# Probabilities times values with the values stationary, in four 32-column strips, and the result turned back by two transposes

## The edit

In `values` the block of values with its ones (32 columns: 16 values of two heads, two ones, 14 zeros) becomes the stationary operand, and the probabilities of 64 queries move. One call makes 16 matmuls in place of 8, each into one of four strips of 32 partitions. The result has values on its partitions, so ACT copies it to `o_sb` (`keep_o`), PE turns it with two transposes (`turn_o`), and DVE divides with two instructions over 128 partitions in place of four over 64. Orders are changed: `turn_o` of tile 1 stands where `turn_attn` of tile 1 stood, `turn_attn` of tile 1 comes after `turn_front`, layer 1 goes ahead of `project_out`, `normalise_attn` of tile 1 moves to the next turn behind `shift` 2, and that of tile 0 behind `lo_ffn` 3.

```diff
--- before
+++ after
@@ -45,16 +45,15 @@
 FF = 512
 FM = FF // P
 FT = 2 * FM // 2
-VC = DH + 1
-OC = 2 * 2 * VC
+VC = 32
 EPS = 1e-5
 SCALE = float(DH) ** -0.5
 LAG = 4
 
 
 MISC = [
-    ("out_t1", 3, 1), ("front_t", 0, 0), ("wo", 3, 1), ("qk", 0, 0), ("pv0", 2, 1), ("v", 1, 0),
-    ("out_t0", 2, 1), ("xn2_t", 3, 0), ("y_t", 4, 1), ("pv1", 2, 0), ("y", 4, 1),
+    ("o_t1", 3, 1), ("front_t", 0, 0), ("out_t1", 3, 1), ("wo", 3, 1), ("qk", 0, 0), ("pv0", 2, 1), ("o_t0", 2, 0),
+    ("v", 1, 0), ("out_t0", 2, 1), ("xn2_t", 3, 0), ("y_t", 4, 1), ("pv1", 2, 0), ("y", 4, 1),
 ]
 
 STACKS = 3
@@ -112,7 +111,9 @@
 
         q_st = [sb(f"q_st{n}", [P, G, TILES, 4, SEQ], F32R) for n in range(STACKS)]
         k_st = [sb(f"k_st{n}", [P, G, 4, CH], F32R) for n in range(STACKS)]
-        v_bd = [sb(f"v_bd{n}", [P, NB, HP, 2 * VC]) for n in range(2)]
+
+        v_bd = [sb(f"v_bd{n}", [P, NB, HP, VC]) for n in range(2)]
+        o_sb = [sb(f"o_sb{n}", [P, 2, P]) for n in range(TILES)]
         row_max = [sb(f"row_max{n}", [P, UH]) for n in range(2)]
         shifted = [sb(f"shifted{n}", [P, UH * SEQ]) for n in range(2)]
         probs = [sb(f"probs{n}", [P, UH // 2, P]) for n in range(UNITS)]
@@ -190,8 +191,8 @@
 
         scores_made, max_made, shift_done, scores_turned, exp_done = (
             sem(n) for n in ("scores_made", "max_made", "shift_done", "scores_turned", "exp_done"))
-        pv_made, den_done, attn_turned, wo_made = (
-            sem(n) for n in ("pv_made", "den_done", "attn_turned", "wo_made"))
+        pv_made, o_turned, den_done, attn_turned, wo_made = (
+            sem(n) for n in ("pv_made", "o_turned", "den_done", "attn_turned", "wo_made"))
 
         st2_done, mv2_done, ve2_done, rs2_done, xn2_done = (
             sem(n) for n in ("st2_done", "mv2_done", "ve2_done", "rs2_done", "xn2_done"))
@@ -346,13 +347,19 @@
                 if p == 0:
                     kept(pe, "v", c)
                 o = misc(f"pv{p}", c)
-                for hp in range(HP):
-                    mm = pe.matmul(o[:, hp * OC:(hp + 1) * OC].rearrange("p (b c) -> p b c", b=2),
-                                   probs[2 * p + hp // 4][:, hp % 4, :], v_bd[c % 2][:, 2 * p:2 * p + 2, hp, :], start=True, stop=True)
+                for a in range(2):
+                    for b in range(2):
+                        for n in range(4):
+                            mm = pe.matmul(o[32 * n:32 * n + 32, (2 * a + b) * SEQ:(2 * a + b + 1) * SEQ], v_bd[c % 2][:, 2 * p + b, 4 * a + n, :],
+                                           probs[2 * p + a][:, n, b * SEQ:(b + 1) * SEQ], start=True, stop=True)
                 mm.then_inc(pv_made, 1)
 
+            def turn_o(c, p):
+                kept(pe, f"pv{p}", c)
+                turn(misc(f"o_t{p}", c), 0, o_sb[p]).then_inc(o_turned, 1)
+
             def turn_attn(c, p):
-                kept(pe, f"pv{p}", c)
+                kept(pe, f"o_t{p}", c)
                 o = misc(f"out_t{p}", c)
                 pe.transpose(o[:, 0:P], attn[p][:].rearrange("p a b d -> p (a b d)"), ident[:]).then_inc(attn_turned, 1)
 
@@ -449,15 +456,17 @@
                 if live(i - 2):
                     scores(i - 2, 2)
                 if live(i - 3):
-                    turn_attn(i - 3, 1)
+                    turn_o(i - 3, 1)
                 if live(i - 2):
                     turn_scores(i - 2, 1)
                 if live(i):
                     turn_front(i)
                 if live(i - 3):
+                    turn_attn(i - 3, 1)
+                if live(i - 4):
+                    layer1(i - 4, 2)
+                if live(i - 3):
                     project_out(i - 3)
-                if live(i - 4):
-                    layer1(i - 4, 2)
                 if live(i):
                     project_qk(i)
 
@@ -470,6 +479,8 @@
 
                 if i == 1:
                     keep_warm(16)
+                if live(i - 2):
+                    turn_o(i - 2, 0)
                 if live(i - 1):
                     scores(i - 1, 0)
                     project_v(i - 1)
@@ -529,8 +540,13 @@
                 src = misc_of("v")[:, 0:NB * SEQ].rearrange("p (b a d) -> p b a d", b=NB, d=DH)
                 for r in range(2):
                     rows = slice(r * SEQ, (r + 1) * SEQ)
-                    cp = act.copy(v_bd[c % 2][rows, :, :, r * VC:r * VC + DH], src[rows])
+                    cp = act.copy(v_bd[c % 2][rows, :, :, r * DH:(r + 1) * DH], src[rows])
                 cp.then_inc(free_misc("v"), 1)
+
+            def keep_o(c, p):
+                act.wait_ge(pv_made, TILES * c + p + 1)
+                wait(act, o_turned, TILES * (c - 1) + p + 1)
+                act.copy(o_sb[p][:].rearrange("p a q -> p (a q)"), misc_of(f"pv{p}")[:, 0:2 * P]).then_inc(free_misc(f"pv{p}"), 1)
 
             def keep_attn_t(c, p):
                 act.wait_ge(attn_turned, TILES * c + p + 1)
@@ -570,11 +586,13 @@
             for i in range(turns):
 
                 if live(i - 3):
-                    keep_attn_t(i - 3, 1)
+                    keep_o(i - 3, 1)
                 if live(i - 2):
                     exp(i - 2, 1)
                 if live(i):
                     keep_front(i)
+                if live(i - 3):
+                    keep_attn_t(i - 3, 1)
                 if live(i - 4):
                     hi_ffn(i - 4, 2)
                 if live(i):
@@ -582,6 +600,7 @@
 
                 if live(i - 2):
                     exp(i - 2, 2)
+                    keep_o(i - 2, 0)
                 if live(i - 4):
                     hi_ffn(i - 4, 3)
 
@@ -692,19 +711,13 @@
 
             def normalise_attn(c, p):
 
-                dve.wait_ge(pv_made, TILES * c + p + 1)
+                dve.wait_ge(o_turned, TILES * c + p + 1)
                 wait(dve, attn_turned, TILES * (c - 1) + p + 1)
-                o = misc_of(f"pv{p}")[:, 0:HP * OC].rearrange("p (a b r c) -> p b a r c", a=HP, b=2, r=2)
-                for b in range(2):
-                    rows = slice(b * SEQ, (b + 1) * SEQ)
-                    op = dve.reciprocal(inv_den[p][rows], o[rows, b, :, :, DH])
-                op.then_inc(den_done, 1)
+                o = misc_of(f"o_t{p}")[:, 0:HP * VC].rearrange("p (a c) -> p a c", a=HP)
+                dve.reciprocal(inv_den[p][:], o[:, :, 2 * DH:2 * DH + 2]).then_inc(den_done, 1)
                 dve.wait_ge(den_done, TILES * c + p + 1)
-                for b in range(2):
-                    rows = slice(b * SEQ, (b + 1) * SEQ)
-                    op = dve.tensor_tensor(attn[p][rows], o[rows, b, :, :, 0:DH],
-                                           inv_den[p][rows].unsqueeze(3).broadcast_to([SEQ, HP, 2, DH]), ALU.mult)
-                op.then_inc(free_misc(f"pv{p}"), 1)
+                dve.tensor_tensor(attn[p][:], o[:, :, 0:2 * DH].rearrange("p a (r d) -> p a r d", r=2),
+                                  inv_den[p][:].unsqueeze(3).broadcast_to([P, HP, 2, DH]), ALU.mult).then_inc(free_misc(f"o_t{p}"), 1)
 
             def add_attention(c):
 
@@ -722,7 +735,7 @@
             dve.wait_ge(v_zeroed, 2)
             for n in range(2):
                 for r in range(2):
-                    op = dve.memset(v_bd[n][r * SEQ:(r + 1) * SEQ, :, :, r * VC + DH:r * VC + DH + 1], 1.0)
+                    op = dve.memset(v_bd[n][r * SEQ:(r + 1) * SEQ, :, :, 2 * DH + r:2 * DH + r + 1], 1.0)
             op.then_inc(v_ones, 1)
             dve.memset(q_st[0][:].bitcast(U32), 0).then_inc(q_zeroed, 1)
             dve.wait_ge(in_b, 64)
@@ -759,21 +772,23 @@
                 if live(i - 2):
                     shift(i - 2, 2)
                 if live(i - 3):
-                    add_attention(i - 3)
+                    normalise_attn(i - 3, 1)
                 if live(i + 1):
                     stats1(i + 1)
+                if live(i - 3):
+                    add_attention(i - 3)
                 if i < STACKS - 1:
                     dve.memset(q_st[i + 1][:].bitcast(U32), 0).then_inc(q_zeroed, 1)
 
+                if live(i - 2):
+                    shift(i - 2, 3)
                 if live(i - 3):
                     normalise(dve, i - 3, xn2, mv2, rs2, rs2_done, xn2_done, xn2_turned)
-                if live(i - 2):
-                    shift(i - 2, 3)
+
+                if live(i - 4):
+                    lo_ffn(i - 4, 3)
                 if live(i - 2):
                     normalise_attn(i - 2, 0)
-
-                if live(i - 4):
-                    lo_ffn(i - 4, 3)
                 if live(i - 1):
                     shift(i - 1, 0)
                 if i == 0:
@@ -786,8 +801,6 @@
 
                 if live(i - 1):
                     shift(i - 1, 1)
-                if live(i - 2):
-                    normalise_attn(i - 2, 1)
                 if closing(i):
                     lo_ffn(i - 3, 0)
                     lo_ffn(i - 3, 1)
```

More of the change, by code:

```diff
@@ L457, in _ @@
                 if live(i - 3):
-                    project_out(i - 3)
+                    turn_attn(i - 3, 1)
```

(2 more changed lines are left out.)

## The program it belongs to

```python
scores = jnp.einsum('bhqd,bhkd->bhqk', query, key) / jnp.sqrt(jnp.asarray(Dk, query.dtype))
attn = jax.nn.softmax(scores, axis=-1)
x = jnp.einsum('bhqk,bhkd->bhqd', attn, value)
x = x.transpose(0, 2, 1, 3).reshape(B, S, D)
return jnp.einsum('bsd,ed->bse', x, w_o) + b_o
...
x = x + attention(layernorm(x), ctx_1024, ctx_1024, ...)
x = x + ffn(layernorm(x), k0, k1, k2, s0, s1, s2)     # 128 -> 512 -> 512 -> 128
```

## Baseline

| measure | before |
|---|---|
| median of 3 runs | 317.07 us (316.29 to 317.73) |
| profiled execution, its own time / its span | 318.44 us / 315.7 us |
| PE busy | 283.7 us, 90% of the span |
| DVE busy | 226.1 us, 72% |
| ACT busy | 152.9 us, 48% |
| PE's share of the chain that ended last | 70%, `values` (L350) 15% |
| PE in 152 to 168 us | 15.86 of 16.00 us, clock 1.00 |
| `values` L350: records, busy | 512, 60.1 us |
| DVE row maximum L679, subtraction L682, mean of one | 683 ns, 692 ns |
| DVE reciprocal L700, product L705, mean of one | 255 ns, 289 ns |
| ACT copy of 128x256 out of a bank, at 161.35 us | 0.37 us |

### Its profile

The page is one execution under the profiler, slowest core; times in us unless marked ns, Lnnn a source line. Parts: engine busy times, 40 slices in busy tenths (PEclk is TensorE's granted clock), DMA queues, the critical chain, the costliest instruction groups (busy, mean ns, idle before and its releaser), DMA issues.

```text
span 315.7 us, 6670 instructions
## 1 busy us (share of the span) xinstructions
PE 283.7 (90%) x2408; PEld 269.7 (85%) x2408; DVE 226.1 (72%) x570; ACT 152.9 (48%) x325; POOL 129.4 (41%) x136
## 2 busy tenths in 40 slices
PE   5456858899999999999999999999999999998873
PEld 5245758799999999999999999999999999998863
DVE  4896638686868687868778686969686768886531
ACT  2322524455464645555555564746555463544332
POOL 5387641617080908071625344362718060202011
PEclk9557959799999999999999999999999999999998
DMA  2565796974637382728373646556463737200000
GB/s 72 161 163 148 187 276 182 296 206 105 177 67 188 74 197 68 194 70 201 85 177 107 160 124 146 139 128 160 105 177 79 179 82 178 71 19 1 19 17 17
DMA packets 56575, 41.06 MB, mean 130 GB/s; under 512 B 4960, under 2 KB 55520, under 8 KB 56544
## 3 DMA queue, kind: packets, MB, share of 16 engines
q1 hardware_dynamic: 56544, 40.65, 50.7%
HBM read 21.76 MB, written 18.87 MB: 129 GB/s over the span
## 4 chain that ended last, share of the span: by engine, by line
PE 70%; DVE 9%; issue 7%; DMA 5%; SPq 4%; POOL 2%; ACT 1%; POOLq 0%; DVEq 0%
PE ffn_ps L421 17%; PE misc_ps L350 15%; PE score_ps L333 8%; PE turned_ps L317 8%; PE misc_ps L432 5%; PE misc_ps L391 3%; PE misc_ps L317 3%; DMA k_st<-scr 3%; PE misc_ps L357 3%; PE ffn_ps L408 2%; PE misc_ps L364 2%; DMA scr<-parts 2%; SPq L286 2%; PE misc_ps L380 2%; DVE attn L705 2%
## 5 line engine op out<-in xcount | busy, mean ns | idle before, releaser
L622 POOL TENSOR_TENSOR rs<-ve,minus_half 128x2 f32<-128x2 f32 x32 | 23.3, 729 | 167.9 <-DVE ve L667 167.9
L514 ACT ACTIVATE h<-ffn_ps 128x512 fp32r<-128x512 f32 x64 | 38.0, 597 | 91.9 <-PE ffn_ps L421 62.3
L421 PE MATMUL ffn_ps<-h,w 128*128 128x256 f32 x512 | 68.9, 287 | 0.0
L421 PEld LDWEIGHTS ffn_ps<-h,w 128*128 128x128 f32 x512 | 63.3, 189 | 0.0
L350 PE MATMUL misc_ps<-v_bd,probs 128*128 128x36 f32 x512 | 60.1, 274 | 0.9 <-DVE xn_t L785 0.9
L350 PEld LDWEIGHTS misc_ps<-v_bd,probs 128*128 128x128 f32 x512 | 59.7, 192 | 1.3 <-issue 1.3
L333 PE MATMUL score_ps<-k_st,q_st 128*128 128x256 f32 x256 | 47.2, 308 | 7.7 <-DMA k_st<-scr 7.7
L679 DVE TENSOR_REDUCE row_max<-score_ps 128x8 f32<-128x512 f32 x64 | 43.7, 683 | 10.4 <-PE score_ps L333 10.3
L690 DVE SCALAR_TENSOR_TENSOR h<-ffn_ps,h 128x512 fp32r<-128x512 f32 x48 | 31.5, 685 | 25.0 <-ACT h L514 24.8
L682 DVE TENSOR_TENSOR shifted<-score_ps,row_max 128x512 f32<-128x512 f32 x64 | 44.3, 692 | 2.2
L333 PEld LDWEIGHTS score_ps<-k_st,q_st 128*128 128x128 f32 x256 | 37.7, 199 | 9.2 <-DMA k_st<-scr 8.3
(11 more groups left out here) (74 smaller groups left out, 368.1 us busy)
## 6 DMA issues: line engine op xcount, KB each, us to landing
scr<-parts SPq DMA_DIRECT2D x64, 256.0 KB, 4.4
q_st<-scr SPq DMA_DIRECT2D x64, 128.0 KB, 3.2
k_st<-scr SPq DMA_DIRECT2D x64, 128.0 KB, 3.2
out_dram<-x_all SPq DMA_DIRECT2D x16, 128.0 KB, 4.3
x_all<-in_x_dram SPq DMA_DIRECT2D x1, 512.0 KB, 5.4
ctx_all<-in_ctx_dram SPq DMA_DIRECT2D x1, 512.0 KB, 6.3
x_all<-in_x_dram SPq DMA_DIRECT2D x1, 384.0 KB, 6.4
ctx_all<-in_ctx_dram SPq DMA_DIRECT2D x1, 384.0 KB, 7.2
```

Source lines behind the costliest of these rows:

```text
L421: mm = pe.matmul(ffn_ps[f % 2][:, j * CH:(j + 1) * CH], w1[:, k, m * P:(m + 1) * P], h1[:, part, k, :], start=(k == 0 and part == 0), stop ...
L514: act.activation(h[:, 0, m:m + 2, :], ffn_ps[f % 2][:].rearrange("p (m t) -> p m t", m=2), ACT.Relu).then_inc(ffn_hi, 1)
```

## Expected

The prediction took PE to bound the middle of the kernel (15.86 of 16.00 us busy). Per full turn, -1.25 + 1.7 + 0.75 = +1.2 us; over seven or eight full turns +8 us, to 325 us, range 307 to 336 us.

## On the chip

Run time went up by 6.6%.

| measure | before | after |
|---|---|---|
| median of 4 runs each, side by side | 316.86 us (316.29 to 317.73) | 338.16 us (336.57 to 338.38) |
| ratio, 95% interval | | 1.0659 (1.0618 to 1.0700): slower |
| span of the profiled execution | 315.7 us | 336.6 us |
| PE busy in it | 283.7 us | 264.2 us |
| a turn, from one `turn_attn` of tile 1 to the next, mean of twelve | 16.63 us | 17.87 us |

A forecast was written before the change was run, and what follows sets the result against it.

The forecast's parts named there:

- The product in strips gets cheaper, to 0.87 us a call: In `values`: 27 ns a record, 32 records in 0.87 us instead of 1.71 us; two calls a turn save 1.7 us.
- The two pairs of transposes cost 0.43 us a turn: On PE: two pairs of transposes, at 107 ns a transpose, take back 0.43 us of the saving.
- `turn_attn` of tile 1 waits for the division, PE stands still for 1.7 us at the start of a turn: Start of turn: `turn_attn` 1 can start only 3.5 us after `scores` 2; PE has 1.8 us of work, idles about 1.7.
- The middle of the turn costs 0.75 us more: Mid-turn: relu, correction and division precede `turn_attn` 0, at 159.8, where PE is ready near 159.0: 0.75 us more.
- A full turn becomes 1.2 us longer: Per full turn: -1.25 us of PE work, +1.7 us wait at the start, +0.75 us mid-turn, together +1.2 us.
- Only seven or eight turns count in full, so +8 us: Whole kernel: seven or eight turns count fully, filling and closing ones in part since PE already idles there: +8 us.
- The strongest way to the other side: a call costs 0.5 us and the waits halve, 305 us: Strips overlap well, DVE runs ahead: a turn loses about 0.8 us, 305 us; chance of faster by over 0.5%: 0.28.

## Afterwards

### Why the prediction was right in direction and wrong in size

The prediction, 325 us within 307 to 336, forecast slower; the time is 338 us. The main cause of the outcome: PE, which stood idle for 1.1 us in 140 before, waits 2.75 us in every full turn (one round of the loop that every engine runs, with five chunks in work) for ScalarE's copy and VectorE's division of the attention result, which the turning back has put between TensorE's instructions; that is more than the 1.5 us of PE time that the change takes off a turn (16.63 us before, 17.87 - 2.75 = 15.12 us after). Three kinds of run show it. The strips without the turning back, in a kernel that leaves out the copy and the two transposes, took 291.0 us, 8% below the kernel before. With nothing but the order of work changed, the same instructions took 313.2 us (two steps moved) and 306.5 us (four steps) in place of 338. And most of the loss hung on one choice that came with the turning back: with the division of tile 0 alone put ahead of VectorE's correction of layer 1 again, the kernel took 323.0 us.

**The product in strips gets cheaper, to 0.87 us a call.** Right in kind, too small a gain. A call takes 0.58 us, so two calls give 2.25 us a turn and not 1.7 us. I had estimated 27 ns a record, going down from the 39 ns of `project_v` with its two strips. The trace of the kernel after shows what carries over: one strip starts a record about every 56 ns in the product and about every 58 ns in `project_v`, and the strips run side by side, so four of them give 14 ns a record and two 29 ns. The Trainium skill says in "TensorE: Matmul & The Clock Gate", section "Wait — 56ns, not 53.3ns?", that start to start never drops below about 25 ns. By that rule the 32 records of a call would take 0.8 us, an estimate; the trace shows 18 ns a record over the whole call, so the measurement decides against it across strips. In one strip, with 56 ns, nothing here speaks against it.

**The two pairs of transposes cost 0.43 us a turn.** Right: from the start of each pair to the start of what follows it was 3.26 us in eight turns, 0.41 us a turn. Not in the sum were some 0.2 us a turn for going over to the strips.

**`turn_attn` of tile 1 waits for the division, PE stands still for 1.7 us at the start of a turn.** Right in mechanism, and near in size: 1.06 us for the division behind correction and row maximum, and ahead of it 0.48 us for the copy `o_sb` behind the relus, which the prediction didn't name, 1.54 us together. The prediction let VectorE's second correction end 1.5 us behind the start of `scores`. In the row of the kernel before that it cites, it ends at 1.8 us (165.09 + 1.28); in the kernel after it ended at 1.5 us (152.47 + 1.39 against 152.33).

**The middle of the turn costs 0.75 us more.** Right in mechanism, too small: 1.21 us. I looked only for the instruction that needs the divided data. Half of the wait belongs to another one, `project_v`, whose bank holds the undivided result. With nothing changed but the bank of the transposed result, the kernel took 329.6 us, and the wait was 0.69 us, close to the 0.75 us of the prediction, and stood where the prediction had it, ahead of the transpose of the divided data.

**A full turn becomes 1.2 us longer.** Right, 1.24 us, but partly by luck: the gain was 0.5 us a turn larger than forecast, the waiting 0.3 us larger, and the 0.2 us of going over were missing, and these nearly cancel.

**Only seven or eight turns count in full, so +8 us.** This is the step that failed. Twelve turns are full ones, and they lost 14.8 us. The page before could have told it: PE's row of tenths has nines from 63 to 284 us, over 13 turns of 16.6 us. Seven turns at 1.2 us are 8.4 us already, so the sum put the filling and closing turns at nothing, because PE idles in them anyway; they lost 6 us, 5.1 of it at the end. There the work that covers a wait is missing as well. PE's timeline of the kernel after shows it in the first two turns that begin no new chunk (280.89 us lies in the first, 299.38 and 307.55 us in the second):

```profile
280.89 0.30 PE L364 MATMUL misc_ps<-ident,attn 128*128 128x128 f32 x1 [1.49 <-DVE attn L719]
280.94 3.50 PE L428 MATMUL ffn_ps<-h,w 128*128 128x256 f32 x16
...
299.38 0.30 PE L364 MATMUL misc_ps<-ident,attn 128*128 128x128 f32 x1 [1.49 <-DVE attn L719]
299.43 2.17 PE L428 MATMUL ffn_ps<-h,w 128*128 128x256 f32 x16
...
307.55 0.33 PE L364 MATMUL misc_ps<-ident,attn 128*128 128x128 f32 x1 [1.68 <-DVE attn L719]
```

The transposes of the next chunk's front (0.43 us) no longer stand ahead of `turn_attn` of tile 1, and its wait grew from 1.06 to 1.49 us. In the second turn `project_v` is gone too, and the wait in the middle is 1.68 us in place of 1.21. And layer 1 took 3.50 us at 280.94, with a granted clock of 0.50, where it takes 2.17 us at full clock; such stretches, which the prediction had no term for, make some 2.7 of the closing's 5.1 us in the profiled execution. Whether they are in every execution is not shown.

With 1.2 us a turn and all 16 chunks counted, the same terms give 19 us and 336 us. That this is so close to 338 is in part chance, since the ends lost what they lost by other terms, the clock among them.

**The strongest way to the other side: a call costs 0.5 us and the waits halve, 305 us.** With 0.8 us off a turn, the 12 us that it took off the time are some 15 turns, where the forecast itself counted seven or eight. Half of it came true: a call did cost near 0.5 us (0.58). The other half, that VectorE relieved of two instructions a tile would run ahead and halve the waits, did not: DVE doesn't reach the division late because it is busy all the time but because its order puts it behind a correction, which waits for a relu, which waits for a PE result. Shortly ahead of the two divisions it stood idle for 0.74 and 0.85 us, waiting for PE and for ACT's relu. Less work elsewhere can't shorten that.

### What to carry to other kernels

A step added between two engines costs little work and much order. For every instruction of the bounding engine, write down which one on another engine releases it and what stands ahead of that one there; then count the bounding engine's own work in between, at both ends of each new hop (data and bank). If it is less than the way round, the difference is paid once for every chunk, the filling and closing ones included. Here a product at a third of its price first made the kernel 21 us slower, and 8.5 us faster than before once four steps stood elsewhere in the order.

### What the hardware showed that was not expected

- Matmuls of 32 stationary columns in four column strips run side by side. The records of one call of the kernel after, loads and matmuls (the three figures behind the colon are the shortest, median and longest in ns):

```profile
L353 PEld LDWEIGHTS misc_ps<-probs,v_bd x32: 106/110/110, 150.5 to 150.9; 128*32 128x32 f32 x32
L353 PE MATMUL misc_ps<-probs,v_bd x32: 219/219/243, 150.5 to 150.9; 128*32 128x64 f32 x32
```

The timeline has the call from 150.47 to 151.12 us, and the last of its 32 records starts 0.22 us ahead of that, so the mean distance is (0.65 - 0.22) / 31 = 14 ns. The single records come in fours, one for each strip, 7 ns apart, and the next four mostly 36 ns behind, so one strip starts a record every 56 ns. With 64 stationary columns in two strips (`project_v`, 0.69 us for 16 records of 222 ns) they come in pairs about 58 ns apart, 31 ns a record over the whole group; with 128 columns and 36 moving ones it is 107 ns. The Trainium skill states in "TensorEngine Tiling (Array Packing)", section "Key Properties", that different tiles can load weights and multiply in parallel; the trace agrees, with loads of 110 ns and matmuls of 219 ns of four strips under way at once.
- Going over between whole-array matmuls and strips leaves a small gap, 0.1 us ahead of each call and about 0.15 us from the start of its last record to the start of the next group (0.58 us for the call, 0.43 us of it up to the last start). At 32 calls that is 3 us of PE time ahead of the calls.
